# Gated sums of two expert layers: odd tiles on TensorE with gate-scaled identities, and unread products before them

**Trace summary.** How to read it: one execution, slowest core, us unless ns; L and a number is a source line. 1 busy time by engine, 2 the same in 40 slices (tenths; PEclk the granted TensorE clock), 3 DMA queues, 4 the chain that set the end, 5 groups by cost and what they waited for, 6 DMA issues and landing times.

```text
span 219.3 us, 4207 instructions
## 1 busy us (share of the span) xinstructions
PE 170.6 (78%) x1180; PEld 142.6 (65%) x1180; DVE 122.0 (56%) x485; ACT 87.7 (40%) x239; POOL 76.8 (35%) x104
## 2 busy tenths in 40 slices
PE   6989999717998999998402999524969999989900
PEld 6757686603488999998301487312359999989900
DVE  0867979789323445543319995999512233411345
ACT  2255845538043442222300423208225566665400
POOL 7393000000777500675740000000477715554600
PEclk9999999955699999999955799965699999999955
DMA  5991000003479766771141000003277855630053
GB/s 179 357 420 59 1 0 1 3 0 97 132 227 317 237 189 195 223 244 51 55 157 46 1 1 0 0 0 90 60 213 241 289 167 172 180 98 36 36 189 112
DMA packets 16965, 27.83 MB, mean 127 GB/s; under 512 B 2472, under 2 KB 8368, under 8 KB 16432
## 3 DMA queue, kind: packets, MB, share of 16 engines
q1 hardware_dynamic: 14752, 22.77, 32.4%
q0 software_dynamic: 2048, 4.20, 5.9%
q10 hardware_dynamic: 144, 0.61, 0.8%
HBM read 23.90 MB, written 3.67 MB: 126 GB/s over the span
## 4 chain that ended last, share of the span: by engine, by line
PE 50%; DVE 22%; DMA 13%; issue 6%; POOL 5%; ACT 2%; DVEq 0%; SPq 0%; POOLq 0%
PE bank L1018 20%; PE bank L1033 14%; DMA xblk<-tokens,slot_tok 4%; POOL xblk L378 4%; PE bank L1055 3%; DMA ysel<-answers 2%; DVE stats L539 2%; DVE ysel L783 2%; DMA answers<-ysort,slot_pair 2%; DMA xin<-x_tok 2%; PE bank L968 2%; DMA tokens<-xn 2%; PE bank L941 2%; PE bank L1008 1%; DVE top_i L545 1%
## 5 line engine op out<-in xcount | busy, mean ns | idle before, releaser
L378 POOL DMA_INDIRECT xblk<-tokens,slot_tok x32 | 30.7, 958 | 88.3 <-DMA tokens<-xn 42.5
L1018 PE MATMUL bank<-xT,wcur 128*128 x432 | 57.9, 277 | 1.2 <-issue 1.2
L1018 PEld LDWEIGHTS bank<-xT,wcur 128*128 128x128 f32 x432 | 52.5, 192 | 2.2 <-issue 1.8
L383 POOL DMA_INDIRECT answers<-ysort,slot_pair x32 | 31.1, 973 | 36.7 <-DVE ysort L748 35.5
L514 ACT ACTIVATE hidT<-bank,b_sb 128x128 f32<-128x128 f32 x92 | 26.3, 369 | 23.8 <-PE bank L1033 15.7
L769 DVE TENSOR_TENSOR hidT<-act_in,bank 128x256 f32<-128x256 f32 x31 | 13.1, 421 | 27.8 <-PE bank L1033 22.1
L748 DVE SCALAR_TENSOR_TENSOR ysort<-bank,mine,ysort 128x128 f32 x54 | 18.8, 347 | 14.9 <-PE bank L1033 14.5
L878 PE MATMUL bank<-xnT,ident_wr 128*128 128x512 f32 (+1 forms) x20 | 15.2, 885 | 11.8 <-DVE xin L783 11.8
L1033 PE MATMUL bank<-w_sb,hidT 128*128 x184 | 24.1, 275 | 0.0
L476 ACT ACTIVATE act_in<-bank 128x256 f32<-128x256 f32 x31 | 11.9, 384 | 26.3 <-PE bank L1018 26.3
L1033 PEld LDWEIGHTS bank<-w_sb,hidT 128*128 128x128 f32 x184 | 22.3, 192 | 0.0
(11 more groups left out here) (211 smaller groups left out, 272.9 us busy)
## 6 DMA issues: line engine op xcount, KB each, us to landing
wcur<-w SPq DMA_DIRECT2D x54, 256.0 KB, 3.4
wo_sb<-wo SPq DMA_DIRECT2D x2, 1024.0 KB, 8.5
w_sb<-w SPq DMA_DIRECT2D x2, 1024.0 KB
ysel<-answers SPq DMA_DIRECT2D x8, 256.0 KB, 3.4
tokens<-xn SPq DMA_DIRECT2D x4, 256.0 KB, 2.4
col<-cols ACTq DMA_DIRECT2D x1, 600.5 KB, 4.4
xin<-x_tok SPq DMA_DIRECT2D x4, 128.0 KB, 4.3
xblk<-tokens,slot_tok POOLq DMA_INDIRECT x32, 3.7
```

Source lines behind the costliest of these rows:

```text
L378: pool.indirect_dma_start(xblk[:, j, :], None, tokens[m], bass.IndirectOffsetOnAxis(ap=slot_tok[:, j:j + 1], axis=0)).then_inc(blk_in[j], 16)
L383: pool.indirect_dma_start(answers[m], bass.IndirectOffsetOnAxis(ap=slot_pair[:, j:j + 1], axis=0), ysort[:, j, :], None).then_inc(y_out[m] ...
L1018: ins = mm(bank[2 + b % 2][:, c * P:(c + 1) * P], wcur[:, b % WSLOTS, c * P:(c + 1) * P], xT[:, bass.ds(at, 1), :], start=True, stop=True)
```

**Starting point.**

- median of 3 runs: 220.84 us (220.26 to 221.42)
- profiled execution, its own time: 221.08 us
- its span: 219.3 us
- mean granted TensorE clock: 0.882
- TensorE busy: 170.6 us (78%)
- VectorE busy: 122.0 us (56%)
- ScalarE busy: 87.7 us (40%)
- chain that ended last: PE 50%, DVE 22%, DMA 13%
- of that chain, line 783 (the sums), writing ysel: 2%

**Reference program.**

```python
x = x + attention_conv(layernorm_c(x))           # block 1
t = tokens(x)
t = t + ffn0(layernorm_t(t))                     # 16 experts, top 2, silu(x@w0)*(x@w1)@wo
x = image(t)
x = x + conv_block(layernorm_c(x))               # depthwise 3x3, relu, prune, 1x1, relu, prune
t = tokens(x)
t = t + ffn1(layernorm_t(t))                     # 8 experts, top 2, gelu(x@W1+b1)@W2+b2
# in either ffn, for each token:  out = sum over its 2 experts of gate[e] * y[e]
```

**Patch.** Of each pair of tiles VectorE keeps the even one. For the odd one ScalarE makes identity matrices scaled by the two gates, one for each token of the partition, as soon as the units are through; TensorE adds gate0-identity x answer0, gate1-identity x answer1 and identity x (x) in one bank, and ScalarE copies the bank out. `CLOCK_CONV`'s unread products go; in their place TensorE issues seven unread 512-column products after the last unit of the first layer, and four after the bias products of the second. ScalarE's load of the table for the square root now stands behind its copies.

```diff
 PARTS = [slice(t, t + 2) for t in range(0, NT, 2)]
-CLOCK_ROUTE, CLOCK_CONV = 3, 4
+CLOCK_ROUTE, CLOCK_SUM0, CLOCK_SUM1 = 3, 14, 8
 PAD = HH + 2
...
         gates = sb("gates", [P, NT, TOPK])
+        gate_diag = sb("gate_diag", [P, NT // 2, TOPK, P])
         in_blk = sb("in_blk", [P, NG, NG], fp16)
...
             sem(n) for n in ("conv_tr", "pad_in", "taps_done", "conv_mm", "relu1", "keep1", "pw_mm", "relu2", "keep2", "back_mm", "x3_done")]
+        gates_made, diag_made, sum_mm, sum_copy = sem("gates_made"), sem("diag_made"), sem("sum_mm"), sem("sum_copy")
         x2_done, out_ready, out_done = sem("x2_done"), sem("out_ready"), sem("out_done")
...
                 sp.wait_ge(out_ready, q + 1)
+                sp.wait_ge(sum_copy, len(PARTS) + q + 1)
                 sp.dma_start(out[:, tiles, :], xn[:, tiles, :]).then_inc(out_done, 16)
...
+            def combine(m, dst):
+
+                act.wait_ge(gates_made, 2 * m + 2)
+                for q in range(len(PARTS)):
+                    for k in range(TOPK):
+                        nc.scalar.activation(gate_diag[:, q, k, :], ident[:], ACT.Copy, scale=gates[:, 2 * q + 1, k:k + 1]).then_inc(diag_made, 1)
+                for q, tiles in enumerate(PARTS):
+                    act.wait_ge(sum_mm, len(PARTS) * m + q + 1)
+                    nc.scalar.copy(dst[:, tiles.stop - 1, 0:C], bank[(2, 3, 5, 6)[q]][:, 0:C]).then_inc(sum_copy, 1)
+
             def route(m):
...
             steps(0, experts0)
+            combine(0, x2)
...
                 nc.scalar.copy(gateT[:, hf * 512:(hf + 1) * 512], bank[hf][0:E1, :]).then_inc(gateT_done, 1)
+            combine(1, xn)
...
                 link(nc.vector.tensor_scalar_add(den[:], egap[:], 1.0))
-                link(nc.vector.reciprocal(gates[:, :, 0], den[:]))
-                step(nc.vector.tensor_tensor(gates[:, :, 1], gates[:, :, 0], egap[:], ALU.mult))
-                settle()
+                nc.vector.reciprocal(gates[:, :, 0], den[:]).then_inc(gates_made, 1)
+                dve.wait_ge(gates_made, 2 * m + 1)
+                nc.vector.tensor_tensor(gates[:, :, 1], gates[:, :, 0], egap[:], ALU.mult).then_inc(gates_made, 1)
+                dve.wait_ge(gates_made, 2 * m + 2)
...
-                tiles = PARTS[q]
+                t = PARTS[q].start
                 dve.wait_ge(ysel_in[m][q], 16)
-                for k in range(TOPK):
-                    for t in range(tiles.start, tiles.stop):
-                        ins = nc.vector.scalar_tensor_tensor(out=ysel[:, t, 0, :] if k == 0 else dst[:, t, 0:C], in0=ysel[:, t, k, :], scalar=gates[:, t, k:k + 1],
-                                                             in1=x[:, t, 0:C] if k == 0 else ysel[:, t, 0, :], op0=ALU.mult, op1=ALU.add)
-                        if k == 0:
-                            step(ins)
-                    settle()
-                ins.then_inc(done, 1)
-
+                link(nc.vector.scalar_tensor_tensor(out=ysel[:, t, 0, :], in0=ysel[:, t, 0, :], scalar=gates[:, t, 0:1], in1=x[:, t, 0:C], op0=ALU.mult, op1=ALU.add))
+                nc.vector.scalar_tensor_tensor(out=dst[:, t, 0:C], in0=ysel[:, t, 1, :], scalar=gates[:, t, 1:2], in1=ysel[:, t, 0, :],
+                                               op0=ALU.mult, op1=ALU.add).then_inc(done, 1)
...
                 for t in range(tiles.start, tiles.stop):
+                    if t % 2 == 1:
+                        dve.wait_ge(sum_copy, q + 1)
                     row_stats(t, x2[:, t, 0:C])
...
-            def keep_clock(halves):
+            def keep_clock(halves, at=7):
                 for n in [512] * (halves // 2) + [256] * (halves % 2):
-                    mm(bank[7][:, 0:n], ident[:], xnT[:, 0:n], start=True, stop=True)
+                    mm(bank[at][:, 0:n], ident[:], xnT[:, 0:n], start=True, stop=True)
...
+            def combine(m, x):
+
+                pe.wait_ge(diag_made, NT * (m + 1))
+                for q, tiles in enumerate(PARTS):
+                    t = tiles.stop - 1
+                    pe.wait_ge(ysel_in[m][q], 16)
+                    at = bank[(2, 3, 5, 6)[q]][:, 0:C]
+                    for k in range(TOPK):
+                        mm(at, gate_diag[:, q, k, :], ysel[:, t, k, :], start=k == 0, stop=False)
+                    mm(at, ident[:], x[:, t, 0:C], start=False, stop=True).then_inc(sum_mm, 1)
+
             def experts(m, down):
...
-            pe.wait_ge(x2_done, len(PARTS) - 1)
-            keep_clock(CLOCK_CONV)
+            pe.wait_ge(y_done[0], NB0)
+            keep_clock(CLOCK_SUM0, 2)
+            combine(0, x1)
             for t in range(NT):
...
                     ins.then_inc(b2_mm, 1)
+            keep_clock(CLOCK_SUM1, 2)
+            pe.wait_ge(b2_added, 2)
+            combine(1, x3)
```

**After the run.** The kernel now needs 0.72% less time.

The changed kernel takes 219.28 us (median of 17 runs, 217.65 to 221.81), the kernel before in the same runs 220.46 us. The ratio is 0.9928, 95% interval 0.9902 to 0.9954: 0.7% faster, about 1.6 us. The ratio compares fast executions only, which leaves out the one of 221.81 us. The means of the runs that it compares are 219.10 and 220.69 us, 1.6 us apart, while the medians are 1.2 us apart. The profiled execution took 220.58 us with a span of 218.5 us, the second longest of the 17, and its mean granted clock was 0.914.

The account below looks back on a forecast made before the run. The prediction took VectorE alone to bound the kernel around both sums, with TensorE idle. From 220.8 us it took 2.0 (first sum), added 1.0 (convolution), took 0.4 (last sum): 219.4 us, range 217.4 to 221.4.

Parts of the forecast that it names:

- VectorE saves 2.0 us in the first sum, four times 0.5: First sum: VectorE's products halve, a pair falls from 1.75 to about 1.25 us, and four pairs save 2.0 us.
- TensorE is idle between its sums and the transposes, the clock falls there, and the convolution loses 1.0 us: Convolution's start: after some 3.5 us idle, TensorE's products run at twice their price for about 2 us, losing 1.0 us.
- At the end the clock falls before the new filler, which then delays the sums, so that 0.4 of 1.2 us stays: Last sum: at the fallen clock the filler takes up to 1.77 us per 512 columns; 0.4 of 1.2 us gain is kept.
- VectorE ends 1.6 us sooner in the last sum: Last sum: a pair becomes about 0.75 us on VectorE, which ends about 1.6 us sooner.
- The sum: Whole kernel: 220.8 - 2.0 (first sum) + 1.0 (convolution) - 0.4 (last sum) = 219.4 us.
- The strongest way to end slower: Half clock in the convolution's whole first part (+2.5 us) and the last sums (+1.0 us): 222.3 us; slower by over 0.5%: 0.18.

**Why the prediction was right in its outcome, with one step off.**

The prediction was 219.4 us, 1.4 us less than before, and faster; measured were 219.28 us, 0.7% faster (ratio 0.9928, interval 0.9902 to 0.9954).

The main cause: VectorE alone bounded both gated sums, and giving half of its products to idle TensorE shortened them. From the first product of the first sum to the first transpose the profile has 8.79 us before and 6.80 us after; from the first product of the last sum to the end 7.14 and 6.30 us. The convolution gives back a part of it, since TensorE's clock is at half when it starts. With only the last sum changed the kernel was 0.7 us faster, with only the first 1.0 us, which together is the whole gain. With only the unread products (the fillers, which keep TensorE busy ahead of the sums) added to the kernel before it was as before (ratio 0.9991, interval 0.9953 to 1.003), so these are not the cause; but they are its condition, since without them the changed kernel took 221.41 us beside 220.28 us of the kernel before (ratio 1.0031, interval 0.9992 to 1.007), and the gain was gone.

Point by point:

- *VectorE saves 2.0 us in the first sum, four times 0.5.* The total was right: 1.99 us, and between 1.98 and 1.99 in each of the three profiles with the new first sum and its unread products. Its parts were not: a pair fell from 1.75 to 1.16 us, more than to the 1.25 forecast, but the first pair took 1.56 us, as VectorE waited for TensorE's sum and ScalarE's copy of its odd tile. Only from the second pair on was TensorE's part (0.7 us for a pair at full clock) hidden.
- *TensorE is idle between its sums and the transposes, the clock falls there, and the convolution loses 1.0 us.* The mechanism was right. The gap was 2.96 us (118.58 to 121.54; forecast was one of 3.5 from 117 us on; that TensorE had stopped at 107.4 us in the kernel before was misread, its last product ended at 107.23), the granted clock fell to 0.50 in it, and the first sixteen records of the convolution took 5.36 us and not 3.46. The size depends on the execution: 1.9 us there, 0.9 us in the profile with only the first sum changed. With the gap filled by three unread products the records took 3.46 us and the kernel 218.00 us. That kernel is faster than the changed one by 1.3 us by medians, or by 1.6 us by the ratios to the kernel before (0.9928 and 0.9855), but the two intervals leave anything from 0.2 to 3.0 us, and in its profile 0.38 us came from the last sum. The term was perhaps a little too small; that it was off is not shown.
- *At the end the clock falls before the new filler, which then delays the sums, so that 0.4 of 1.2 us stays.* This step missed. The filler followed the bias products without a gap; in the profiled execution the clock stayed at 1.00 from 200 to 216 us, the filler took 3.70 us and was out of the way at 211.99, before the answers landed (212.20). The clock stayed up through the filler in the profiles of all four kernels that have it at the last sum. The last sum gained 0.84 us, twice the 0.4. What kept it below 1.2 was another thing: VectorE and TensorE had become faster than the transfers of the answers and waited up to 0.59 us for them, and the last copy of ScalarE ended 0.53 us after VectorE. The size varies with the landing of the answers: the stretch from the first product to the end took 6.30, 6.66 and 5.92 us in the three profiles with the new last sum at full clock, 7.14, 7.39 and 7.27 us in the three with the old one.
- *VectorE ends 1.6 us sooner in the last sum.* The prediction's own pairs (0.75 us each, where four took 4.8 us) give 1.8 us. VectorE ended 1.34 us sooner, at 215.61 and not 216.95 us, with the wait of 0.59 us in it.
- *The sum.* The end gained 0.4 us more than forecast, and the convolution probably lost more; these two work against each other. The sum also starts from 220.8 us, and the kernel before took 220.46 us beside the changed one. That the 219.4 us were met to 0.1 us is partly luck.
- *The strongest way to end slower* was half clock in both places, 222.3 us. The kernel without its fillers is nearest to it: 221.41 us, with 8.24 us from the first sum to the transposes and 7.32 us from the last one to the end.

What moves within the kernel is the moment at which the clock changes. After almost the same gap it fell 2.1 us behind the last product in the changed kernel (gap of 2.96 us) and 3.4 us behind it in the one with the first sum alone changed (gap of 2.92 us). In the three profiles in which the sixteen records of the convolution started at half clock (the changed kernel, the one with the first sum alone changed, the one without fillers) they took 5.36, 4.35 and 4.81 us. The runs of the changed kernel spread from 217.65 to 220.58 us in sixteen of 17 cases, those of the kernel with the gap filled only from 217.63 to 218.28. The Trainium skill ("TensorE: Matmul & The Clock Gate", Part 1, "What's actually happening") says that the chip's look at activity runs freely and does not begin anew with a kernel, so that the point of change differs between runs. The traces here agree, with 2.1 and 3.4 us for the same kind of gap.

That the gap is the cause of the spread of the times is not shown: six runs of the kernel with the gap filled are few, and the clock can move elsewhere too. The sixteen records of the attention at 11 us took 1.89 us in six of the seven profiles and 3.16 us in that of the changed kernel, where the clock fell at 11.5 us in their midst.

**What to carry to other kernels.**

When work moves to TensorE from an engine that bounds a short stretch, cost it at the clock that TensorE will have there, and look at both sides of it: the wait before, where fillers bought the pace (0.69 us for a pair with them, 1.28 us without), and the gap after, where some 2.9 us of idling cost the next stage 0.9 and 1.9 us in two profiles, and nothing once three more unread products had shortened it to 0.42 us. A filler that the change takes away (here the one ahead of the convolution) is worth as much attention as what it adds. Once the computing is halved, look for the next wait in the same stretch; here it was the landing of the answers.

**What the runs showed of the hardware.**

- The three products of a pair took TensorE 0.69 us at granted clock 1.00 and 1.28 us at 0.50 in the same loop of sums (0.23 and 0.43 us for one of 128 columns), so the level can be read from the chain's entries alone.
- The clock fell inside a gap of 2.96 us, 2.1 us after the last product, though TensorE had been idle for only 0.6 us in the 10 us ahead of it. In the kernel before it fell 2.4 us after the last product (107.2 to 109.6 us), with the unread products alone 3.7 us after it (114.35 to 118.0 us). The long busy stretch ahead did not protect the gap; a gap of 0.42 us in the kernel with three more unread products passed without a fall.
- After the bias products of the last layer, whose operands have only 8 rows, the clock fell sooner where nothing followed: 0.3 us after the last one in the kernel before and in the one with the first sum alone changed, 0.8 us in the one without fillers. Why was not tried.
- In the kernel without fillers the clock rose only at 120.0 us, when the sums (113.9 to 119.3 us) were over and TensorE was idle, and fell again at 123.5, in the midst of the transposes (122.0 to 124.3 us). Here the granted clock followed TensorE's work with a delay: the sums ran wholly at half clock, and the rise came too late for them and was over before the convolution's sixteen records, which took 4.81 us and not 3.46.
